# A long-convolution and LoRA kernel: the order of its first two steps rearranged, and no filler transposes ahead of the first convolution

## The chip, the cores and the metric

The kernel runs on one core of a Trainium2 chip. The metric is the device time of one execution in microseconds. The time before is the median of three runs, 426.86 us (426.54 to 429.42).

## The reference

Two layers, each added to its input, work on x of 32 batches, 64 heads and 1024 times, in f32. The first is a causal convolution over time: each head has a response K of 1024 values, the real part of a sum over 64 complex exponentials, and the layer's output is masked by a length of each batch. The second multiplies along the same axis of 1024 by a weight matrix, and adds a bias and a low-rank term whose first factor is one of five, chosen by an index of each batch.

```python
K = 2.0 * einsum('hn,hnl->hl', Ct, exp(dtA[:, :, None] * arange(L))).real   # per head
y = causal_convolution(x, K) + x * D[:, None]                               # in the reference by FFT of length 2 L
x = x + y * (arange(L) < length[:, None])[:, None, :]
base = einsum('bsi,oi->bso', x, weight) + bias
delta = einsum('bsr,or->bso', einsum('bsi,bir->bsr', x, lora_A[index]), lora_B)
out = x + base + delta * 0.5
```

(The second line is the FFT product of the reference in words.)

## The kernel before, in words

The 64 heads are worked in 16 steps of 4 heads, so 128 rows (4 heads by 32 batches) in each. Every f32 product is made from two rounded parts, a high and a low one, by three matmuls. A step g has these stages:

- The response of its four heads. VectorE's `phases(g)` (lines 649 to 675, six instructions in a chain) reduces the angles, with GpSimd's `phase_parts(g)` (L363 and L365) as a side input; ScalarE makes the sine (`waves`, L440) and the decay (`decays`, L434), which need two different activation tables; VectorE's `powers_of_w(g)` (L680 to L690) makes the matmul's operands, with `coef` last; TensorE's `sum_states(g)` (L985) sums them; VectorE's `responses(g)` (L700, L703) copies the result; `store_k(g)` (L281) writes it to a row buffer in DRAM, `k_rows`, and `load_t(g)` (L295) reads it back, shifted by one for each partition, as a Toeplitz block of 128 x 1024 for each head into `t_raw`.
- The blocks. ScalarE's `high_blocks(g, h)` (L454) rounds a head's block to its high part, VectorE's `low_blocks(g, h)` (L707) takes the rest.
- The input. TensorE's `transpose_x(g)` (L958), ScalarE's `evacuate_x` (L445, L448), and GpSimd's `low_u(g)` (L377, the low part of the input).
- `convolve(g, h)` (L961 to L979) on TensorE for each head, ScalarE's `copy_low_y(g, b)` (L460) and VectorE's `masked(g, b)` (L716 to L722) for two heads each, `residual` (L731), ScalarE's `high_x1` (L466), VectorE's `low_x1` (L736).
- The second layer: `second(g, j, part)` (L996, 24 matmuls of L992 to L994 in each of three parts; the first part also gives the low-rank factor), VectorE's `choose_ax(g)` (L741 to L750), TensorE's `transpose_ax(g)` (L1010), ScalarE's `evacuate_ax`, TensorE's `update(g, part)` (L1016), ScalarE's `finish` (L478), and the store.

The program of each engine is an order written out by hand; engines meet by semaphores alone. Steps 0 and 1 are written out one instruction after another; from step 1 on `pipeline` runs a common `step` function. In it TensorE does `second(g, j, 0)`, then `convolve(g + 1, 0)` and `(g + 1, 1)`, `transpose_ax(g)`, the other two convolutions, and the rest of step g. In step 1 `sum_states(3)` stands between `second(1, 1, 0)` and `convolve(2, 0)`. `transpose_ax(g)` also waits for `responses(g + 2)`.

Ahead of step 0 the eight blocks of 128 rows of the weight are loaded (`load_w`), transposed on TensorE (`transpose_w`, L1054 and L1057), and split in two parts. ScalarE's `high_w(ob)` (L517) makes the high part of each. The low part is made in two ways: for blocks 0, 1, 6 and 7 by VectorE's `low_w` (L894), for blocks 2 to 5 by TensorE's `leave_low` (L1075, it subtracts the high part in place) and ScalarE's `low_w` (L512). `has_low(ob)` makes TensorE wait until the low part has left PSUM. `W_LEFT_LOW` (line 36) says in which order ScalarE does this for blocks 2 to 5, so which count TensorE waits for. The blocks land in buffers that later serve other things (`w_raw`, line 141): 0 to 3 in `t_raw`, 4 and 5 in `w_in`, 6 in `out_sb`, 7 in `x_tok`.

`keep_busy(20)` (L1060) issues 20 transposes of the identity into PSUM columns that nothing reads; it stands between `leave_low(3)` and `convolve(0, 0)`.

SyncE issues nearly all DMAs, in one queue of its own order (from line 318), and waits in it: for x(0) ahead of block 2, for block 1 ahead of block 4, for block 2 ahead of x(1), and for block 3's transposes (`s_w_tr[GH - 1]`) and the zero padding of `k_rows` ahead of `load_t(0)`. `load_t(g)` also waits for `k_rows` of the step. GpSimd makes constants, then waits for `s_coef` (the operands of step 0's `sum_states`) and does `phase_parts(1)` and `phase_parts(2)`, four passes, and `low_u(0)` behind `phases(1)`.

Of the kernel before, what the change touches and what calls it, by code (L numbers as in the profile page):

```python
# [13 lines left out]
P = 128  # L14
B, H, L = 32, 64, 1024
N = 64
R, LABELERS = 32, 5
GH = 4
# [14 lines left out]
W_HIGH = [0, 1, 2, 3, 4, 5, 6, 7]  # L33
W_LOW = [0, 1, 6, 7]
W_LEFT = [2, 3, 4, 5]
W_LEFT_LOW = [2, 4, 3, 5]

MAGIC = 1.5 * 2.0 ** 23
MAGIC14 = 1.5 * 2.0 ** 9
# [18 lines left out]
def build(nc, x, length, labeler, log_dt, C, log_A_real, A_imag, D, weight, bias, lora_A, lora_B, out):  # L58
    with ExitStack() as ctx:
# [6 lines left out]
        def sem(name):  # L66
# [71 lines left out]
        a_raw = sb("a_raw", [P, NB, AR])  # L138

        w_in = sb("w_in", [P, 2, L])  # L140
        w_raw = [*(t_raw[:, i, :] for i in range(GH)), w_in[:, 0, :], w_in[:, 1, :],
                 out_sb[:, 1, :], x_tok[:, 0, :]]
        decay_1 = low_y[:, :, 0:GEN]

        p_out = ps("p_out", [P, 3, 512])
# [34 lines left out]
        s_a_in = sem("s_a_in")  # L180
# [102 lines left out]
        @block.sync  # L283
        def _(sp):
            def load_x(g, j):
                wait(sp, s_xtr, g - 1)
                for h in range(GH):
                    sp.dma_start(x_tok[h * B:(h + 1) * B, j, :], x[:, bass.ds(GH * g + h, 1), :]).then_inc(s_x_in[j], 16)

            def load_t(g):  # L290

                sp.wait_ge(s_k_dram, 16 * (g + 1))
                for h in range(GH):
                    wait(sp, s_tl, GH * (g - 1) + h + 1)
                    sp.dma_start(t_raw[:, h, :], bass.AP(k_dram, (GH * g + h) * ROW, [[1, P], [1, L]])).then_inc(s_t_in[h], 16)  # L295

            def store_out(g, j):
                if isinstance(g, int) and g == GROUPS - 1:
                    store_last(sp, 0, 0)
                    store_last(sp, 0, 1)  # L300
                else:
                    sp.wait_ge(s_out, 3 * g + 3)
                    for h in range(GH):
                        sp.dma_start(out[:, bass.ds(GH * g + h, 1), :], out_sb[h * B:(h + 1) * B, j, :]).then_inc(s_store[j], 16)

            def step(g, j, pair):
                if known(g + 2, 0, GROUPS):
                    load_t(g + 2)
                if known(g + 4, 0, GROUPS):
                    load_x(g + 4, j)  # L310
                if known(g + 3, 0, GROUPS):
                    store_k(sp, g + 3)
                store_out(g, j)

            def load_w(ob):
                sp.dma_start(w_raw[ob], weight[ob * P:(ob + 1) * P, :]).then_inc(s_w_in[ob], 16)

            sp.dma_start(rows_in[:, 0, 0, :], log_A_real).then_inc(s_lg_in, 16)
            sp.dma_start(rows_in[:, 1, 0, :], A_imag).then_inc(s_par_in, 16)
            sp.dma_start(c_in[:, 0, :, :], C).then_inc(s_c_in, 16)  # L320
            load_x(0, 0)
            load_w(0)
            load_w(1)
            sp.wait_ge(s_zero, 1)
            sp.dma_start(bass.AP(k_dram, L, [[ROW, H], [1, P]]), zeros[:, :]).then_inc(s_pad, 16)
            sp.dma_start(d_bc[:, :], D.partition_broadcast(NA)).then_inc(s_d_in, 16)
            sp.dma_start(bias_in[:, :], bias.rearrange("(k p) -> k p", p=P)).then_inc(s_bias_in, 16)
            sp.wait_ge(s_x_in[0], 16 * GH)
            load_w(2)
            load_w(3)  # L330
            sp.wait_ge(s_w_in[1], 16)
            load_w(4)
            sp.wait_ge(s_w_in[2], 16)
            load_x(1, 1)
            sp.wait_ge(s_pad, 16)
            sp.wait_ge(s_w_tr[GH - 1], 1)
            load_t(0)
            load_w(5)
            for r in range(LABELERS):
                sp.dma_start(a_raw[:, :, r * R:(r + 1) * R],  # L340
                             lora_A[r, :, :].rearrange("(k p) r -> p k r", p=P)).then_inc(s_a_in, 16)
            sp.dma_start(b_raw[:, :, :], lora_B.rearrange("(k p) r -> p k r", p=P)).then_inc(s_b_in, 16)
            load_t(1)
            load_w(6)
            load_w(7)
            load_x(3, 1)
            sp.wait_ge(s_w_tr[7], 1)
            load_x(2, 0)
            store_k(sp, 2)
            load_t(2)  # L350
            load_x(4, 0)
            store_k(sp, 3)
            store_out(0, 0)
            pipeline(sp, step)
            for j in range(2):
                sp.wait_ge(s_store[j], 16 * GH * (GROUPS // 2 + j))

        @block.gpsimd
        def _(pool):
# [55 lines left out]
            constant(nc.gpsimd.iota(five[:, :], [[1, LABELERS]], base=0, channel_multiplier=0, **exact))  # L415
            assert made[0] == CONSTANTS

            pool.wait_ge(s_coef, 1)
            phase_parts(1)
            phase_parts(2, turns_l_2)  # L420
            pool.wait_ge(s_phase, 2)
# [7 lines left out]
        def _(act):  # L429
# [7 lines left out]
            def waves(g):  # L437
                act.wait_ge(s_phase, g + 1)
                wait(act, s_ksum, g)
                nc.scalar.activation(wave[:, :, :], whole[:, :, :], ACT.Sin, scale=TWO_PI).then_inc(s_sin, 1)  # L440
# [9 lines left out]
            def high_blocks(g, h):  # L450

                act.wait_ge(s_t_in[h], 16 * (g + 1))
                wait(act, s_conv, GH * (g - 1) + h + 1)
                nc.scalar.activation(t_sb[:, h, 0, :], t_raw[:, h, ::-1], ACT.Copy).then_inc(s_th, 1)  # L454
# [53 lines left out]
            def low_w(ob):  # L508

                cols = slice(AR + ob * P, AR + (ob + 1) * P)  # L510
                act.wait_ge(s_w_left, W_LEFT.index(ob) + 1)
                nc.scalar.activation(wt_l[:, :, cols], p_w[ob], ACT.Copy).then_inc(s_w_la, 1)  # L512

            def high_w(ob):
                cols = slice(AR + ob * P, AR + (ob + 1) * P)
                act.wait_ge(s_w_tr[ob], 1)
                nc.scalar.activation(wt_h[:, :, cols], p_w[ob], ACT.Copy).then_inc(s_w_h, 1)  # L517
# [32 lines left out]
            low_w(2)  # L550
            high_blocks(0, 0)
            waves(1)
            high_blocks(0, 1)
            act.wait_ge(s_bias_tr, 1)
            nc.scalar.activation(bias_p[:, :], p_bias, ACT.Copy).then_inc(s_bias, 1)
# [2 lines left out]
            store_k(act, 1)  # L558
            low_w(4)
            high_blocks(0, 3)  # L560
            low_w(3)
            act.wait_ge(s_wave, 2)
            copy_low_y(0, 0)
            act.wait_ge(s_a_in, 16 * LABELERS)
# [13 lines left out]
            high_blocks(1, 1)  # L578
            high_w(6)
            high_blocks(1, 2)  # L580
            high_blocks(1, 3)
            copy_low_y(1, 0)
            high_w(7)
            evacuate_ax(0)
            decays(2)
            waves(2)
            copy_low_y(1, 1)
            finish(0, 0, 0, 0)
            high_x1(1, 1)
            finish(0, 0, 0, 1)  # L590
# [9 lines left out]
        def _(dve):  # L600
# [104 lines left out]
            def low_blocks(g, h):  # L705
                dve.wait_ge(s_th, GH * g + h + 1)
                V.tensor_tensor(t_sb[:, h, 1, :], t_raw[:, h, ::-1], t_sb[:, h, 0, :].bitcast(F32), ALU.subtract).then_inc(s_tl, 1)  # L707
# [224 lines left out]
            low_w(6)  # L932
            low_blocks(1, 2)
            low_blocks(1, 3)
            phases(2)
            powers_of_w(2)
            low_w(7)
            masked(1, 0)
            masked(1, 1)
            residual(1, 1)  # L940
# [10 lines left out]
        def _(pe):  # L951
# [154 lines left out]
            has_low(1)  # L1106
            transpose_w(4)
            leave_low(3)
            keep_busy(20)
            has_low(2)  # L1110
            convolve(0, 0)
            sum_states(1)
# [26 lines left out]
            convolve(1, 3)  # L1139
            update(0, 0)  # L1140
            has_low(7)
            second(0, 0, 1, lambda: sum_states(2))
            update(0, 1)
            transpose_x(2, 0, 2)
            second(0, 0, 2)
            update(0, 2)
            pipeline(pe, step)

# [20 lines left out]
```

## Time and profile before

| | us |
|---|---|
| median of 3 runs (lowest, highest) | 426.86 (426.54, 429.42) |
| the profiled execution's own time | 428.6 |
| its span in the trace | 426.5 |
| TensorE busy in the span | 400.1 (94%) |
| VectorE busy | 290.6 (68%) |
| ScalarE busy | 211.9 (50%) |
| GpSimd busy | 72.7 (17%) |

All times in the rows further down are microseconds from the start of the span; busy time is the time in which an engine had an instruction under way. PE is TensorE, DVE is VectorE, ACT is ScalarE, POOL is GpSimd, SPq is SyncE's queue. A number behind "L" is a line of the kernel. In brackets stands the idle time of the engine ahead of an instruction, and what released it. The granted clock is a share of full speed: 1.00 is 2.4 GHz, 0.50 is 1.2 GHz.

### The profile page before, as it was taken

How to read it: one execution, taken by the hardware profiler on the slowest of the kernel's cores; microseconds unless marked ns; L12 is line 12 of the kernel's file. 1: busy time of each engine (PE TensorE's matmuls, PEld its weight loads, DVE VectorE, ACT ScalarE, POOL GpSimd, SP SyncE). 2: the span in 40 equal slices, each digit the busy share in tenths (PEclk: the TensorE clock that was granted, in tenths of full speed). 3: DMA queues.
4: the chain of work that ended last, by engine and by line, in shares of the span. 5: the costliest groups of instructions: out<-in, count | busy, mean ns of one | idle time of the engine just before them, and what ended most of it. 6: DMA issues, size and time to landing. Idle time of an engine off the chain costs nothing.

```text
span 426.5 us, 7881 instructions
## 1 busy us (share of the span) xinstructions
PE 400.1 (94%) x2745; PEld 393.1 (92%) x2745; DVE 290.6 (68%) x574; ACT 211.9 (50%) x353; POOL 72.7 (17%) x69
## 2 busy tenths in 40 slices
PE   3388896999999999999999999999999999999996
PEld 2278795999999999999999999999999999999996
DVE  6966785697779676768678587867686776465410
ACT  2937763756364435717373635635381736143201
POOL 2050120421203030212121030302121200102000
PEclk9778996999999999999999999999999999999999
DMA  6449910755544436171625434362817152341011
GB/s 193 167 104 239 324 53 2 224 144 178 137 149 108 156 100 197 55 242 49 220 76 144 145 93 163 100 197 56 240 49 233 63 156 93 93 157 49 2 49 49
DMA packets 26069, 55.98 MB, mean 131 GB/s; under 512 B 12476, under 2 KB 12740, under 8 KB 26052
## 3 DMA queue, kind: packets, MB, share of 16 engines
q1 hardware_dynamic: 25152, 55.40, 43.3%
q10 hardware_dynamic: 900, 0.35, 0.3%
q8 instruction: 11, 0.18, 0.2%
q14 instruction: 6, 0.05, 0.0%
HBM read 47.05 MB, written 8.68 MB: 131 GB/s over the span
## 4 chain that ended last, share of the span: by engine, by line
PE 72%; DVE 2%; ACT 1%; issue 1%; DVEq 0%; ACTq 0%
PE p_out L992 14%; PE p_out L993 14%; PE p_out L994 14%; PE p_conv L976 10%; PE p_conv L978 8%; PE p_conv L973 3%; PE p_conv L974 3%; PE p_conv L958 2%; PE p_out L1016 2%; PE p_k L985 1%; ACT t_sb L454 1%; PE p_k L1010 1%; DVE t_sb L707 1%; ACT u L445 0%; ACT xt L448 0%
## 5 line engine op out<-in xcount | busy, mean ns | idle before, releaser
L992 PE MATMUL p_out<-wt_h,x_h 128*128 128x400 f32 (+1 forms) x384 | 133.9, 349 | 5.2 <-DVE wt_l L894 4.0
L993 PE MATMUL p_out<-wt_l,x_h 128*128 128x400 f32 (+1 forms) x384 | 132.3, 344 | 0.0
L994 PE MATMUL p_out<-wt_h,x_l 128*128 128x400 f32 (+1 forms) x384 | 131.7, 343 | 0.0
L978 PE MATMUL p_conv<-u,t_sb 128*128 128x256 f32 (+7 forms) x512 | 121.2, 252 | 0.0
L707 DVE TENSOR_TENSOR t_sb<-t_raw,t_sb 128x1024 fp32r<-128x1024 f32 x64 | 93.4, 1497 | 33.6 <-ACT t_sb L454 33.6
L978 PEld LDWEIGHTS p_conv<-u,t_sb 128*128 128x128 f32 x512 | 98.7, 193 | 0.0
L976 PE MATMUL p_conv<-u,t_sb 128*128 128x384 f32 (+5 forms) x384 | 91.8, 313 | 0.0
L992 PEld LDWEIGHTS p_out<-wt_h,x_h 128*128 128x128 f32 x384 | 72.9, 190 | 6.2 <-DVE wt_l L894 4.2
L377 POOL TENSOR_TENSOR u<-xt,u 128x1024 fp32r<-128x1024 f32 x16 | 38.4, 2401 | 212.1 <-ACT xt L448 208.5
L976 PEld LDWEIGHTS p_conv<-u,t_sb 128*128 128x128 f32 x384 | 73.6, 192 | 0.0
L993 PEld LDWEIGHTS p_out<-wt_l,x_h 128*128 128x128 f32 x384 | 72.9, 190 | 0.0
L994 PEld LDWEIGHTS p_out<-wt_h,x_l 128*128 128x128 f32 x384 | 72.8, 190 | 0.0
L454 ACT ACTIVATE t_sb<-t_raw 128x1024 fp32r<-128x1024 f32 x64 | 64.4, 1055 | 4.0 <-DMA t_raw<-k_rows 4.0
L460 ACT ACTIVATE low_y<-p_conv 128x384 f32<-128x384 f32 x32 | 15.5, 486 | 70.1 <-PE p_conv L978 67.7
L716 DVE TENSOR_TENSOR low_y<-p_conv,low_y 128x384 f32<-128x384 f32 x32 | 17.8, 557 | 36.8 <-ACT low_y L460 36.8
L973 PE MATMUL p_conv<-u,t_sb 128*128 128x256 f32 (+1 forms) x128 | 39.5, 309 | 2.7 <-DVE t_sb L707 2.7
L466 ACT ACTIVATE x_h<-x 128x512 fp32r<-128x512 f32 x32 | 19.5, 633 | 33.3 <-DVE x L731 33.3
L440 ACT ACTIVATE wave<-whole 128x384 f32<-128x384 f32 x16 | 8.4, 524 | 55.7 <-DVE whole L675 55.6
L974 PE MATMUL p_conv<-u,t_sb 128*128 128x256 f32 (+1 forms) x128 | 35.7, 279 | 0.0
L478 ACT ACTIVATE out_sb<-p_out 128x400 f32<-128x400 f32 (+1 forms) x48 | 21.4, 447 | 24.5 <-PE p_out L1016 24.5
L363 POOL TENSOR_TENSOR turns_l<-par,powers 128x384 f32<-128x384 f32 x15 | 13.5, 899 | 100.0 <-DVE turns_h L668 84.0
L973 PEld LDWEIGHTS p_conv<-u,t_sb 128*128 128x128 f32 x128 | 25.2, 197 | 3.1 <-issue 2.9
(165 smaller groups left out, 460.9 us busy)
## 6 DMA issues: line engine op xcount, KB each, us to landing
t_raw<-k_rows SPq DMA_DIRECT2D x64, 512.0 KB, 6.1
x_tok<-in_x SPq DMA_DIRECT2D x64, 128.0 KB, 2.5
out_x<-out_sb SPq DMA_DIRECT2D x60, 128.0 KB, 2.1
t_raw<-in_L_cond_weight SPq DMA_DIRECT2D x4, 512.0 KB, 4.7
w_in<-in_L_cond_weight SPq DMA_DIRECT2D x2, 512.0 KB, 6.4
a_raw<-in_L_cond_lora_A SPq DMA_DIRECT2D x5, 128.0 KB, 5.8
out_sb<-in_L_cond_weight SPq DMA_DIRECT2D x1, 512.0 KB, 8.5
x_tok<-in_L_cond_weight SPq DMA_DIRECT2D x1, 512.0 KB, 9.8
```

Source lines behind the costliest of these rows:

```text
L377: nc.gpsimd.tensor_tensor(by_head(1), xt[:, j, :, :].rearrange("p k (h b) -> p h k b", h=GH), by_head(0).bitcast(F32), ALU.subtract).then_ ...
L454: nc.scalar.activation(t_sb[:, h, 0, :], t_raw[:, h, ::-1], ACT.Copy).then_inc(s_th, 1)
L466: nc.scalar.activation(x1_h[:, j, half, :], x1[:, half, :], ACT.Copy).then_inc(s_x1h, 1)
L478: nc.scalar.activation(out_sb[:, j, at + skip - AR:at + n - AR], p_out[:, part, skip:n], ACT.Copy).then_inc(s_out, 1)
L707: V.tensor_tensor(t_sb[:, h, 1, :], t_raw[:, h, ::-1], t_sb[:, h, 0, :].bitcast(F32), ALU.subtract).then_inc(s_tl, 1)
L973: T.matmul(o, t_h, u_h, start=(d == 0), stop=False)
L974: T.matmul(o, t_h, u_l, start=False, stop=False)
L976: T.matmul(both[:, :, (d - 2) * B:], t_h, u[:, h, :, 0:n], start=False, stop=False, skip_group_check=True)
L978: last = T.matmul(o, t_l, u_h, start=False, stop=(d == NB - 1))
L992: T.matmul(o, xh, wt_h[:, k, cols], start=(k == 0), stop=False)
L993: T.matmul(o, xh, wt_l[:, k, cols], start=False, stop=False)
L994: return T.matmul(o, xl, wt_h[:, k, cols], start=False, stop=(part == 0 and k == NB - 1))
```

## The change

SyncE's first loads are put in another order: three waits go, weight block 5 and three of the five lora_A loads come ahead of `load_t(0)`, which now waits for the transposes of block 2; three weight blocks land in other buffers, so that `t_raw`'s fourth part is free from the start, and block 7, in block 3's buffer, waits for block 3's transposes. x(2) waits for block 6's transposes in place of block 7's. GpSimd's first `phase_parts` wait for `s_k_d` (the end of `responses(0)`) in place of `s_coef`. ScalarE makes the low part of block 3 ahead of that of block 4, between the sine of step 1 and the second filter block; `high_w(7)` moves ahead of `high_blocks(1, 3)`, and `copy_low_y(1, 1)` ahead of `waves(2)`. VectorE's `low_w(7)` moves ahead of `phases(2)`. TensorE's `keep_busy(20)` goes, and `sum_states(2)` moves from `second(0, 0, 1)` to `second(0, 0, 2)`.

```diff
@@ -33,7 +33,7 @@
 W_HIGH = [0, 1, 2, 3, 4, 5, 6, 7]
 W_LOW = [0, 1, 6, 7]
 W_LEFT = [2, 3, 4, 5]
-W_LEFT_LOW = [2, 4, 3, 5]
+W_LEFT_LOW = [2, 3, 4, 5]
 
 MAGIC = 1.5 * 2.0 ** 23
 MAGIC14 = 1.5 * 2.0 ** 9
@@ -138,8 +138,8 @@
         a_raw = sb("a_raw", [P, NB, AR])
 
         w_in = sb("w_in", [P, 2, L])
-        w_raw = [*(t_raw[:, i, :] for i in range(GH)), w_in[:, 0, :], w_in[:, 1, :],
-                 out_sb[:, 1, :], x_tok[:, 0, :]]
+        w_raw = [*(t_raw[:, i, :] for i in range(3)), w_in[:, 0, :], w_in[:, 1, :],
+                 out_sb[:, 1, :], x_tok[:, 0, :], w_in[:, 0, :]]
         decay_1 = low_y[:, :, 0:GEN]
 
         p_out = ps("p_out", [P, 3, 512])
@@ -312,6 +312,11 @@
                     store_k(sp, g + 3)
                 store_out(g, j)
 
+            def load_a(first, end):
+                for i in range(first, end):
+                    sp.dma_start(a_raw[:, :, i * R:(i + 1) * R],
+                                 lora_A[i, :, :].rearrange("(k p) r -> p k r", p=P)).then_inc(s_a_in, 16)
+
             def load_w(ob):
                 sp.dma_start(w_raw[ob], weight[ob * P:(ob + 1) * P, :]).then_inc(s_w_in[ob], 16)
 
@@ -325,26 +330,23 @@
             sp.dma_start(bass.AP(k_dram, L, [[ROW, H], [1, P]]), zeros[:, :]).then_inc(s_pad, 16)
             sp.dma_start(d_bc[:, :], D.partition_broadcast(NA)).then_inc(s_d_in, 16)
             sp.dma_start(bias_in[:, :], bias.rearrange("(k p) -> k p", p=P)).then_inc(s_bias_in, 16)
-            sp.wait_ge(s_x_in[0], 16 * GH)
             load_w(2)
             load_w(3)
-            sp.wait_ge(s_w_in[1], 16)
             load_w(4)
-            sp.wait_ge(s_w_in[2], 16)
             load_x(1, 1)
+            load_w(5)
+            load_a(0, 3)
             sp.wait_ge(s_pad, 16)
-            sp.wait_ge(s_w_tr[GH - 1], 1)
+            sp.wait_ge(s_w_tr[2], 1)
             load_t(0)
-            load_w(5)
-            for r in range(LABELERS):
-                sp.dma_start(a_raw[:, :, r * R:(r + 1) * R],
-                             lora_A[r, :, :].rearrange("(k p) r -> p k r", p=P)).then_inc(s_a_in, 16)
+            load_w(6)
+            load_a(3, LABELERS)
             sp.dma_start(b_raw[:, :, :], lora_B.rearrange("(k p) r -> p k r", p=P)).then_inc(s_b_in, 16)
             load_t(1)
-            load_w(6)
+            sp.wait_ge(s_w_tr[3], 1)
             load_w(7)
             load_x(3, 1)
-            sp.wait_ge(s_w_tr[7], 1)
+            sp.wait_ge(s_w_tr[6], 1)
             load_x(2, 0)
             store_k(sp, 2)
             load_t(2)
@@ -415,7 +417,7 @@
             constant(nc.gpsimd.iota(five[:, :], [[1, LABELERS]], base=0, channel_multiplier=0, **exact))
             assert made[0] == CONSTANTS
 
-            pool.wait_ge(s_coef, 1)
+            pool.wait_ge(s_k_d, 1)
             phase_parts(1)
             phase_parts(2, turns_l_2)
             pool.wait_ge(s_phase, 2)
@@ -550,6 +552,7 @@
             low_w(2)
             high_blocks(0, 0)
             waves(1)
+            low_w(3)
             high_blocks(0, 1)
             act.wait_ge(s_bias_tr, 1)
             nc.scalar.activation(bias_p[:, :], p_bias, ACT.Copy).then_inc(s_bias, 1)
@@ -558,7 +561,6 @@
             store_k(act, 1)
             low_w(4)
             high_blocks(0, 3)
-            low_w(3)
             act.wait_ge(s_wave, 2)
             copy_low_y(0, 0)
             act.wait_ge(s_a_in, 16 * LABELERS)
@@ -578,13 +580,13 @@
             high_blocks(1, 1)
             high_w(6)
             high_blocks(1, 2)
+            high_w(7)
             high_blocks(1, 3)
             copy_low_y(1, 0)
-            high_w(7)
             evacuate_ax(0)
             decays(2)
+            copy_low_y(1, 1)
             waves(2)
-            copy_low_y(1, 1)
             finish(0, 0, 0, 0)
             high_x1(1, 1)
             finish(0, 0, 0, 1)
@@ -932,9 +934,9 @@
             low_w(6)
             low_blocks(1, 2)
             low_blocks(1, 3)
+            low_w(7)
             phases(2)
             powers_of_w(2)
-            low_w(7)
             masked(1, 0)
             masked(1, 1)
             residual(1, 1)
@@ -1106,7 +1108,6 @@
             has_low(1)
             transpose_w(4)
             leave_low(3)
-            keep_busy(20)
             has_low(2)
             convolve(0, 0)
             sum_states(1)
@@ -1139,10 +1140,10 @@
             convolve(1, 3)
             update(0, 0)
             has_low(7)
-            second(0, 0, 1, lambda: sum_states(2))
+            second(0, 0, 1)
             update(0, 1)
             transpose_x(2, 0, 2)
-            second(0, 0, 2)
+            second(0, 0, 2, lambda: sum_states(2))
             update(0, 2)
             pipeline(pe, step)
 
```

## Rows read from the trace of the kernel before

**Rows 1.** Busy time in a stretch: us, then PE, PEld, DVE, ACT, POOL, clock, DMA, GB/s.
```profile
100.00:426.00 326.00, 322.82 (x2226) 319.25 (x2224) 216.90 (x374) 153.13 (x256) 52.23 (x33) 1.00 0.40 120
```
**Rows 2.** Timeline of PE, 20 to 34 us: start, length, instruction, [idle before].
```profile
22.53 1.27 PE L1054 MATMUL p_conv<-ident,t_raw 128*128 128x128 f32 x5
...
27.75 0.72 PE L1075 MATMUL p_out<-wt_h,minus 128*128 128x512 f32 x2
28.30 2.35 PE L1063 MATMUL p_k<-ident 128*128 128x128 f32 x20
33.35 0.55 PE L973 MATMUL p_conv<-u,t_sb 128*128 128x256 f32 x1 [2.70 <-DVE t_sb L707]
```
**Rows 3.** Timeline of PE, 68 to 115 us.
```profile
68.92 0.70 PE L992 MATMUL p_out<-wt_h,x_h 128*128 128x400 f32 x1 [4.02 <-DVE wt_l L894]
...
74.18 0.44 PE L985 MATMUL p_k<-wave,coef 128*32 128x32 f32 x8
...
76.47 1.03 PE L958 MATMUL p_conv<-ident,x_tok 128*128 128x128 f32 x8
77.26 0.43 PE L992 MATMUL p_out<-wt_h,x_h 128*128 128x400 f32 x1
...
81.73 0.34 PE L1016 MATMUL p_out<-b,ax4t 128*128 128x400 f32 x1
...
86.18 0.44 PE L985 MATMUL p_k<-wave,coef 128*32 128x32 f32 x8
...
90.83 0.33 PE L1010 MATMUL p_k<-ident,ax 128*128 128x128 f32 x1
...
114.78 0.30 PE L1010 MATMUL p_k<-ident,ax 128*128 128x128 f32 x1 [0.25 <-DVE ax L750]
```
**Rows 4.** Busy time in slices of 1 us; the third number from the end is the clock.
```profile
33.00:34.00 1.00, 0.65 (x3) 0.68 (x4) 0.97 (x4) 1.00 (x3) 0.00 (x0) 0.56 1.05 430
...
36.00:37.00 1.00, 1.00 (x8) 1.00 (x7) 0.00 (x0) 0.00 (x0) 0.00 (x0) 0.74 1.30 197
...
67.00:68.00 1.00, 0.00 (x0) 0.00 (x0) 0.96 (x4) 0.00 (x0) 0.00 (x0) 0.62 0.00 0
...
74.00:75.00 1.00, 1.00 (x11) 0.78 (x11) 0.31 (x2) 0.00 (x0) 0.00 (x0) 0.96 0.00 0
```
**Rows 5.** Timeline of SP's queue: the four loads of load_t(0).
```profile
26.50 1.84 SPq L295 DMA_DIRECT2D t_raw<-k_rows  x4
```
**Rows 6.** Timeline of DVE, 21 to 28 us.
```profile
21.89 0.95 DVE L703 TENSOR_TENSOR k_raw<-k_raw,d 32x4 f32<-32x4 f32 x1
...
25.18 0.54 DVE L656 TENSOR_TENSOR turns_h<-par,powers 128x384 f32<-128x384 f32 x1
...
27.72 0.56 DVE L675 TENSOR_TENSOR whole<-turns_h,whole 128x384 f32<-128x384 f32 x1
```
**Rows 7.** Timeline of DVE, 69 to 85 us.
```profile
69.45 0.55 DVE L722 TENSOR_TENSOR x<-low_y,mask 128x384 f32<-128x384 f32 x1
...
74.97 0.15 DVE L703 TENSOR_TENSOR k_raw<-k_raw,d 32x4 f32<-32x4 f32 x1
...
84.14 0.29 DVE L690 TENSOR_TENSOR coef<-by_re,by_im 128x128 f32<-128x128 f32 x1
```
**Rows 8.** DMA issues by line, 20 to 45 us: KB each, median us to landing.
```profile
k_rows<-k_raw ACTq DMA_DIRECT2D x2, 16.0 KB, 2.1
```
**Rows 9.** Timeline of ACT: high_blocks(0, 0).
```profile
30.89 1.06 ACT L454 ACTIVATE t_sb<-t_raw 128x1024 fp32r<-128x1024 f32 x1 [2.49 <-DMA t_raw<-k_rows]
```
**Rows 10.** Timeline of POOL, 20 to 31 us.
```profile
20.92 0.83 POOL L363 TENSOR_TENSOR turns_l<-par,powers 128x384 f32<-128x384 f32 x1 [15.95 <-DVE coef L690]
...
23.69 1.00 POOL L365 TENSOR_TENSOR turns_l<-turns_l,offset 128x384 f32<-128x384 f32 x1
28.36 2.36 POOL L377 TENSOR_TENSOR u<-xt,u 128x1024 fp32r<-128x1024 f32 x1 [3.68 <-DVE whole L675]
```
**Rows 11.** Line L707 over the whole run: ns min/median/max, first and last start.
```profile
L707 DVE TENSOR_TENSOR t_sb<-t_raw,t_sb x64: 1206/1220/2600, 32.0 to 388.8; 128x1024 fp32r<-128x1024 f32 x64
```

## The prediction

> **What bounds the kernel now.** I read the busy time by stretch first. From 100 us to the end TensorE is busy 322.8 of 326 us at the full granted clock [rows 1], so there only what TensorE computes, or the time at which it gets there, can move the end. The change leaves the matmuls of the loop alone; what it can win lies ahead of 100 us, and each microsecond by which TensorE enters the loop earlier comes off the end. The TensorE timeline of the start shows the first large hole: twenty filler transposes end at 30.65 (28.30 and 2.35), then TensorE idles 2.70 us for the first convolution at 33.35, released by VectorE's low part of the filter blocks [rows 2]. The timeline of the next steps shows the second: 4.02 us ahead of 68.92, where second(0, 0, 1) waits for the low part of the last weight block; behind it the only idle at a step's turn is 0.25 us at 114.78 [rows 3]. Each hole costs twice. With TensorE idle since 30.65 the granted clock fell from 1.00 to 0.50 (2.4 to 1.2 GHz) at 33.1, since the slice 33 to 34 has a mean of 0.56; with TensorE idle since 64.9 it fell at 67.2 (0.62). It rose again at 36.5 (0.74) and 74.1 (0.96) [rows 4]: 3.2 and 5.2 us behind the first matmul, at half speed, so 1.6 and 2.6 us of work lost.
>
> The sum is made against the profiled execution's own 428.6 us (span 426.5 and 2.1 around it). The median of the runs is 426.86; I carry the difference over to the median.
>
> **Part 1, SyncE's order and the first filter blocks.** Three waits go, so weight blocks 2 to 4 and x(1) are issued earlier, block 5 and three lora_A loads come ahead of load_t(0), and load_t(0) waits for the transposes of block 2 instead of 3. Nothing computes from the early loads before 20 us, so they gain nothing themselves. The lora_A issues I take as hidden: SyncE has nothing else to do between about 11 us and the wait for block 2; were they not through by then, load_t(0) would be late by the rest. Today load_t(0) is issued at 26.50 [rows 5], behind block 3's transposes. Block 2's end at 22.53 + 1.27 = 23.8 [rows 2]. The other condition is k_rows in DRAM: its store follows VectorE's L703, which takes 0.95 us at 21.89 [rows 6], while GpSimd's L365 runs; at 74.97 it takes 0.15 [rows 7]. With GpSimd now waiting for s_k_d it ends at 22.05 instead of 22.84, and with 2.1 us to landing [rows 8] k_rows is there at 24.2. So load_t(0) moves from 26.50 to 24.25, by 2.25 us. ScalarE began on the first block 4.4 us after the issue, at 30.89 [rows 9]; now at 28.65.
>
> It doesn't all arrive. GpSimd's four passes start 0.14 us behind their release, at 22.2 instead of 20.92, 1.26 later, and end at 24.69 + 1.26 = 25.95 [rows 10], while VectorE's phases(1) moves 0.79 earlier, from 25.18 to 24.4 [rows 6]. Today the two don't overlap. Low bound of the price: none, and phases(1) ends at 27.5 (28.28 today). High bound: they exclude each other. The low-block lines say so: 1.22 us in the median, at most 2.60 [rows 11], and L703 above ended with L365. Then phases(1)'s first step waits to 24.87, GpSimd's last pass to 25.3 and ends at 26.2, and the five steps left (25.75 to 28.28 today, an estimate from rows 6) end at 28.7. I take this end, as the rows are of the same two engines. low_u(0), behind phases(1), runs 28.8 to 31.15 (2.36 us today [rows 10]), and VectorE's first low block, ready at 29.7, waits for that too: 31.15 + 1.1 = 32.2, first convolution at 32.35 instead of 33.35. Gain 1.0; at the other bound low_u(0) ends at 29.95, the convolution starts at 31.2, gain 2.1. The Trainium skill (SBUF — State Buffer, section "SBUF: two separate sides") calls the port pair that VectorE and GpSimd share an exclusive lock, held for a whole instruction: by it the gain is 1.0, without it 2.1. The 2.60 us row agrees with it.
>
> **Part 2, no filler.** The twenty transposes lie ahead of a hole of 2.70 us, so leaving them out frees no time. TensorE now idles from 27.75 + 0.72 = 28.47 to 32.35, 3.9 us instead of 2.70 [rows 2]. The rows give 1.6 us lost after a hole of 2.70 and 2.6 after one of 4.02 [rows 2 to 4]. The second is nearer in length, but two holes make no curve: I take the middle, 2.1, which is 0.5 more than today, and keep 0 and 1.0 more as bounds. From the first convolution to second(0, 0, 0) work and tail are the same, so the start comes out 1.0 - 0.5 = 0.5 us earlier.
>
> **Part 3, ScalarE's low_w(3) ahead of high_blocks(0, 1), and W_LEFT_LOW.** One ScalarE pass of 1.0 us stands earlier, one fewer behind. The second filter block is then ready some 32 us, when VectorE is still at the first; TensorE needs it after 36. Nothing gained or lost; without that cover 1.0 us lost.
>
> **Part 4, high_w(7) and low_w(7) ahead of phases(2), sum_states(2) one part later.** In today's times (the shift of the start apart): block 7's transposes end about 58.3, high_w(7) runs to 59.4, high_blocks(1, 3) to 60.4, VectorE's low block to 61.6, still ahead of convolve(1, 3) at 62.4, and low_w(7) is done near 62.8. So second(0, 0, 1) starts at 64.75 instead of 68.92, at full clock: 4.2 us of waiting and 2.6 of slow clock are gone. What is late next? The chain through VectorE. The sine of step 2 now comes behind copy_low_y(1, 1), which waits for convolve(1, 3); masked(1, 0) comes out 0.45 us earlier, ending at 69.55 instead of 70.0 [rows 7]. transpose_x(2) waits for that. Then 0.8 us for it (76.47 to 77.26) and 15 of the 24 matmuls of a part (77.26 to 81.73 is 4.47, so 2.8): sum_states(2) starts at 73.25 instead of 74.18 [rows 3], only 0.93 us earlier, since it was moved one part back. Behind it on VectorE stand responses(2) (its end is L703 at 74.97 today), low_x1(1), phases(3), powers_of_w(3) to the coef at 84.14 + 0.29 [rows 7], the four low blocks, responses(3) and choose_ax(1): all move by 0.93, and by no more. TensorE ends update(0, 2) at 75.5 and second(1, 1, 0) (81.9 to 86.18 today [rows 3]) at 79.75, and stands there until coef(3) at 83.5, then for the low block until 84.75 (84.43 - 0.93 + 1.22 [rows 7, 11]). The hole of 4 us has moved one step on. Convolutions (2, 0) and (2, 1) take 4.3 us at full clock; with 2.1 us lost as above they end at 91.15, where transpose_ax(1) stood at 90.83 [rows 3]: 0.3 us later than today. Bounds: 0.95 earlier if the clock holds (choose_ax(1) then sets it, at 89.9), 0.8 later with 2.6 lost. With VectorE 0.93 ahead, the 0.25 us of idling at 114.78 goes: 0.25 gained.
>
> **Sum.** 1.0 - 0.5 - 0.3 + 0.25 = 0.45 us earlier: the profiled 428.6 goes to 428.15, the median 426.86 to 426.4.
>
> **The rivals.** A is the forecast: the hole moves from second(0, 0, 1) to step 1, and the start gains half a microsecond: 426.4.
>
> B, the start pays in full: GpSimd and VectorE don't collide, the convolution starts at 31.2 behind a hole of 2.7 like today's, and no clock is lost beyond today's: 2.1 - 0.3 + 0.25 = 2.05, 424.8. For it: no row of today has phase steps beside GpSimd's passes at the start. Against it: the low block of 2.60 us.
>
> C, the clock holds in both holes: the slices show it at 1.00 until 33.1 with TensorE idle for 2.4 us, so a convolution at 31.2 could start before a fall; 2.1 + 1.6 + 0.95 + 0.25 = 4.9, 422.0. Against it: both holes of today lost it.
>
> D, slower: the missing filler decides. The clock is at 1.2 GHz when convolve(0, 0) begins and stays there as after the longer hole: 1.0 - 1.0 = 0 at the start, 0.8 lost in step 1, and the 0.25 at 114.78 not regained: 427.7. It decides from the point where the slow stretch behind 32.35 lasts over 5.2 us (3.2 and twice the 1.0 gained). The Trainium skill (TensorE: Matmul & The Clock Gate, section "Why this matters for your kernels") advises against long idle gaps between bursts of matmuls, and the missing filler makes one longer. The falls at 33.1 and 67.2 agree with it.
>
> E, slower: the lora_A loads hold up load_t(0), each microsecond beyond 24.25 for one of the end; with 3 us, 429.4. Against it: over 12 us of SyncE's time for them.
>
> **How the numbers follow.** A 0.55, B 0.17, C 0.07, D 0.16, E 0.05. Predicted 426.4. The range reaches from B with the clock of step 1 kept (2.1 + 0.95 + 0.25 = 3.3 earlier, 423.5) to D with 0.7 of E, 428.4. About 1% (4.3 us) is what a measurement of this kernel can tell from no change: only C and the far end of E reach it. Faster 0.08, same 0.86, slower 0.06.
>
> **What would show it.** Right: load_t(0) issued near 24.3; L703 at 0.15; a step of phases(1) stretched beside GpSimd; a first low block of about 2.4 us; no idle ahead of second(0, 0, 1); and 3 to 5 us of idling between second(1, 1, 0) and convolve(2, 0), with a granted clock of 0.50 behind it. Wrong: transpose_ax(1) 2 us or more ahead of 90.83, a first convolution before 31.5, or no fall of the clock in step 1.

## The result, and the profile after

The changed kernel takes 435.51 us (median of 4 runs, 434.79 to 437.31) against 426.7 us before: 1.0181 times the time, 95% interval 1.013 to 1.0232. It is 8.8 us slower. Its profiled execution has a span of 432.7 us, 6.2 more than before. In the runs further down a median is over all executions of a kernel, and a ratio leaves out those more than 1.5% above the kernel's fastest (three of ten in sum2_back, six of ten in first_filler). Each group of runs has its own executions of the kernel before beside it, with medians of 426.81 to 428.07 us, and its ratios are to these.

The moves that were forecast are in the trace, but one of them costs far more than was reckoned. First the start. SyncE's timeline shows load_t(0) at 23.87 where it stood at 26.50 [rows 5]; VectorE's L703 is L705 now and takes 0.15 us where it took 0.95 [rows 6]. Timeline of SP, of DVE and of POOL in the changed kernel:

```profile
23.87 1.77 SPq L295 DMA_DIRECT2D t_raw<-k_rows  x4
```
```profile
21.88 0.15 DVE L705 TENSOR_TENSOR k_raw<-k_raw,d 32x4 f32<-32x4 f32 x1
...
24.22 0.67 DVE L907 CAST len_f<-len_i 128x32 f32<-128x32 int32 x1
...
25.45 1.05 DVE L663 TENSOR_SCALAR whole<-turns_h 128x384 f32<-128x384 f32 x1
...
29.19 2.98 DVE L709 TENSOR_TENSOR t_sb<-t_raw,t_sb 128x1024 fp32r<-128x1024 f32 x1 [0.52 <-ACT t_sb L456]
```
```profile
24.04 0.82 POOL L365 TENSOR_TENSOR turns_l<-par,powers 128x384 f32<-128x384 f32 x1
24.93 1.35 POOL L367 TENSOR_TENSOR turns_l<-turns_l,offset 128x384 f32<-128x384 f32 x1
28.75 2.33 POOL L379 TENSOR_TENSOR u<-xt,u 128x1024 fp32r<-128x1024 f32 x1 [2.47 <-DVE whole L677]
```

Compare the last two listings by their times: a start and a length give the end. The second phase step (L663) takes 1.05 us while GpSimd's last pass runs to 26.28; the first low block (L709) has been under way since 29.19 and ends at 32.17, 1.09 behind low_u(0)'s end at 31.08: an instruction of 1.22 us that lasts 2.98. So 2.6 us of earlier loading become 1.03 of an earlier convolution (32.32, was 33.35 [rows 2]).

Then the moved hole. Timeline of PE in the kernel before and, below it, in the changed kernel:

```profile
49.61 0.42 PE L992 MATMUL p_out<-wt_h,x_h 128*128 128x384 f32 x1 [1.17 <-DVE x_l L736]
...
60.29 0.36 PE L973 MATMUL p_conv<-u,t_sb 128*128 128x256 f32 x1
...
62.42 0.36 PE L973 MATMUL p_conv<-u,t_sb 128*128 128x256 f32 x1
...
86.55 0.39 PE L973 MATMUL p_conv<-u,t_sb 128*128 128x256 f32 x1
...
99.83 0.35 PE L1016 MATMUL p_out<-b,ax4t 128*128 128x400 f32 x1
```
```profile
48.69 0.42 PE L994 MATMUL p_out<-wt_h,x_h 128*128 128x384 f32 x1 [1.17 <-DVE x_l L738]
...
82.91 0.44 PE L987 MATMUL p_k<-wave,coef 128*32 128x32 f32 x8 [3.65 <-DVE coef L692]
84.09 0.55 PE L975 MATMUL p_conv<-u,t_sb 128*128 128x256 f32 x1 [0.74 <-issue]
...
88.08 0.56 PE L975 MATMUL p_conv<-u,t_sb 128*128 128x256 f32 x1
...
92.08 0.47 PE L1012 MATMUL p_k<-ident,ax 128*128 128x128 f32 x1
...
100.21 0.53 PE L1018 MATMUL p_out<-b,ax4t 128*128 128x224 f32 x1
100.54 0.56 PE L994 MATMUL p_out<-wt_h,x_h 128*128 128x400 f32 x1
...
106.60 0.35 PE L1018 MATMUL p_out<-b,ax4t 128*128 128x400 f32 x1
```

The 4.02 us ahead of second(0, 0, 1) [rows 3] are gone, and 3.65 us stand ahead of sum_states(3). Behind it convolve(2, 0) starts at 84.09 and the next at 88.08: 3.99 us for one convolution, and so on to 100.21. Busy time by stretch in the changed kernel, the third number from the end being the granted clock:

```profile
83.00:84.00 1.00, 0.34 (x8) 0.23 (x8) 1.00 (x2) 1.00 (x2) 0.00 (x0) 0.87 1.01 188
87.00:100.00 13.00, 13.00 (x62) 13.00 (x61) 7.81 (x20) 3.00 (x7) 2.20 (x2) 0.50 0.64 204
104.00:105.00 1.00, 1.00 (x7) 1.00 (x6) 0.98 (x2) 1.00 (x2) 0.00 (x0) 0.89 0.00 0
```

The clock fell at 83.7 and rose at 104.2: 20.5 us at 1.2 GHz, with TensorE busy all the time from 84. The stretches of before were 3.4 and 6.8 us long [rows 4]. A convolution takes 2.13 us at 2.4 GHz (60.29 to 62.42 in the trace of before), so four of them and transpose_ax lose 7.5 us, and the first matmuls of second(1, 1, 1) 1.65 more (eleven of them at 0.333 us from start to start instead of 0.182): 9.2 us. The two traces give the same directly: from convolve(2, 0) to update(1, 1) TensorE takes 22.51 us (84.09 to 106.60) where it took 13.28 (86.55 to 99.83).

The sum closes: 0.9 us gained at the start (second(0, 0, 0) at 48.69, was 49.61), and 9.2 of slow clock against the 2.1 reckoned. With all else as forecast that is the forecast's 0.45 us earlier, 0.4 more at the start, and 7.1 later: -0.45 - 0.4 + 7.1 = 6.25 us, against 6.2 between the two spans.

### The profile page after: what moved, and what is told of

It reads as the page before. It is cut to its first block, busy times and chain, and to the rows that moved or that the text cites. A ratio compares the mean times of both kernels' runs of the same rounds, so it can differ in the third digit from the quotient of the medians.

```text
span 432.7 us, 7841 instructions
## 1 busy us (share of the span) xinstructions
PE 404.1 (93%) x2725; PEld 397.3 (92%) x2725; DVE 292.8 (68%) x574; ACT 212.1 (49%) x353; POOL 72.9 (17%) x69
## 4 chain that ended last, share of the span: by engine, by line
PE 84%; DVE 2%; ACT 1%; issue 1%; DVEq 0%; ACTq 0%
PE p_out L994 16%; PE p_out L995 15%; PE p_out L996 15%; PE p_conv L978 13%; PE p_conv L980 10%; PE p_conv L975 4%; PE p_conv L976 3%; PE p_conv L960 3%; PE p_out L1018 2%; PE p_k L987 1%; PE p_k L1012 1%; DVE x_l L738 0%; ACT L436 0%; ACT L442 0%; DVE wave L682 0%
## 5 line engine op out<-in xcount | busy, mean ns | idle before, releaser
L980 PE MATMUL p_conv<-u,t_sb 128*128 128x256 f32 (+7 forms) x512 | 125.6, 259 | 0.0
L709 DVE TENSOR_TENSOR t_sb<-t_raw,t_sb 128x1024 fp32r<-128x1024 f32 x64 | 95.2, 1523 | 33.7 <-ACT t_sb L456 33.7
L980 PEld LDWEIGHTS p_conv<-u,t_sb 128*128 128x128 f32 x512 | 103.7, 202 | 0.0
L978 PE MATMUL p_conv<-u,t_sb 128*128 128x384 f32 (+5 forms) x384 | 96.7, 324 | 0.0
L978 PEld LDWEIGHTS p_conv<-u,t_sb 128*128 128x128 f32 x384 | 77.3, 201 | 0.0
L975 PE MATMUL p_conv<-u,t_sb 128*128 128x256 f32 (+1 forms) x128 | 40.6, 317 | 4.9 <-DVE t_sb L709 4.2
L976 PE MATMUL p_conv<-u,t_sb 128*128 128x256 f32 (+1 forms) x128 | 36.8, 288 | 0.0
L468 ACT ACTIVATE x_h<-x 128x512 fp32r<-128x512 f32 x32 | 19.5, 633 | 31.2 <-DVE x L733 31.2
L975 PEld LDWEIGHTS p_conv<-u,t_sb 128*128 128x128 f32 x128 | 26.3, 206 | 5.5 <-issue 5.4
```

The lines of the kernel that those rows point to most:

```text
L468: nc.scalar.activation(x1_h[:, j, half, :], x1[:, half, :], ACT.Copy).then_inc(s_x1h, 1)
L975: T.matmul(o, t_h, u_h, start=(d == 0), stop=False)
L976: T.matmul(o, t_h, u_l, start=False, stop=False)
L978: T.matmul(both[:, :, (d - 2) * B:], t_h, u[:, h, :, 0:n], start=False, stop=False, skip_group_check=True)
L980: last = T.matmul(o, t_l, u_h, start=False, stop=(d == NB - 1))
```

## The experiments

Theory 1: the loss is the slow clock behind the moved hole. Rivals: the missing filler ahead of the first convolution (theory 2), and, within theory 1, a clock that stays low for its time whatever TensorE does (1b) against one that the convolutions at 1.2 GHz don't bring back (1a).

**fill_hole**: fillers in the hole of step 1.

```diff
+                    keep_busy(28)
                     sum_states(3)
```

> The changed kernel with 28 filler transposes (3.3 us at 0.1175 each) ahead of sum_states(3), in the hole of step 1. Theory 1 (the loss is the slow clock behind that hole: 20.3 us at 1.2 GHz, 10.2 us of work): the granted clock stays at 1.00 from 79 to 105 us, transpose_ax(1) comes at about 89.2, set by choose_ax(1), and the time is about 425 us. Theory 2 (the loss has to do with the missing filler ahead of the first convolution): no change, 435 us. If the hole's own length is the loss and not the clock behind it: 435 us too, as nothing useful starts earlier.

Measured 429.57 us (428.43 to 431.34 in 10 runs), ratio 1.004 (1.0016 to 1.0063): 6 us below the changed kernel's median. The profile, timeline of PE and one stretch by busy time:

```profile
81.65 3.22 PE L1066 MATMUL p_k<-ident 128*128 128x128 f32 x28
85.48 0.44 PE L987 MATMUL p_k<-wave,coef 128*32 128x32 f32 x8 [0.61 <-DVE coef L692]
86.66 0.36 PE L975 MATMUL p_conv<-u,t_sb 128*128 128x256 f32 x1 [0.74 <-issue]
91.64 0.30 PE L1012 MATMUL p_k<-ident,ax 128*128 128x128 f32 x1 [0.57 <-DVE ax L752]
```
```profile
31.00:32.00 1.00, 0.00 (x0) 0.00 (x0) 1.00 (x1) 1.00 (x3) 0.11 (x1) 0.60 1.01 414
41.00:42.00 1.00, 1.00 (x9) 1.00 (x9) 0.93 (x3) 0.10 (x1) 0.00 (x0) 0.78 0.96 205
77.00:106.00 29.00, 27.05 (x199) 26.28 (x198) 23.03 (x43) 17.13 (x29) 7.06 (x6) 1.00 0.71 201
```

From 77 to 106 us the clock is 1.00, and from convolve(2, 0) to transpose_ax(1) it is 4.98 us instead of 7.99: theory 1 holds for step 1. The 425 us expected were missed by 4.6, and the last listing shows where in the profiled execution: in it the first hole cost a stretch of 10.2 us (31.2 to 41.4, through convolve(0, 0) to (0, 3)) where the changed kernel's profile had 3.4, and second(0, 0, 0) starts at 51.24 instead of 48.69. So the first hole costs slow clock too, and not the same amount in each execution.

**fill_after**: fillers behind the hole, so that the clock falls first.

```diff
                     sum_states(3)
+                    pe.wait_ge(s_xt, 3)
+                    pe.wait_ge(s_cm, 4)
+                    for _ in range(20):
+                        T.transpose(p_conv[:, 0, 0:P], ident[:, :], ident[:, :])
```

> The changed kernel with 20 filler transposes behind the hole, between sum_states(3) and convolve(2, 0), so that the hole stays and the clock falls as before. Theory 1a (the convolutions, run at 1.2 GHz, are what doesn't bring the clock back, and dense transposes do): the fillers take about 4.3 us at half speed, the clock rises near their end, and of the 10.2 us lost some 9 come back for 3.5 us paid: 429 to 431 us. Theory 1b (behind such a hole the clock stays low for some 20 us whatever TensorE does): the convolutions are still slow and stand 3.5 us later: 439 us.

Measured 431.95 us (431.06 to 434.04), ratio 1.01 (1.0042 to 1.0159). The profile's clock falls at 85.0, as in the changed kernel in the hole ahead of sum_states(3). Timeline of PE and busy time by stretch:

```profile
86.58 4.53 PE L1028 MATMUL p_conv<-ident 128*128 128x128 f32 x20
90.76 0.56 PE L975 MATMUL p_conv<-u,t_sb 128*128 128x256 f32 x1
```
```profile
85.00:86.00 1.00, 0.00 (x0) 0.00 (x0) 0.93 (x5) 1.00 (x2) 0.00 (x0) 0.51 1.06 410
91.00:92.00 1.00, 1.00 (x7) 1.00 (x7) 0.90 (x4) 1.00 (x1) 0.00 (x0) 0.58 0.10 16
```

It is back at 91.8, 6.8 us later instead of 20.5: that is 5.3 us behind the first of the transposes and 1.1 us into convolve(2, 0), and from there the convolutions run at 2.4 GHz. That speaks for 1a and against 1b, whose 439 us is 5 us above the slowest of the four executions: behind the same hole only the kind of work is another. It is one trace, though, and convolutions can bring the clock back too: behind the first hole of the kernel before they did in 3.2 us [rows 2, 4]. (This execution too had 10.2 us of slow clock at the first hole, which puts it above the 431.)

**sum2_back**: sum_states(2) back in second(0, 0, 1).

```diff
-            second(0, 0, 1)
+            second(0, 0, 1, lambda: sum_states(2))
...
-            second(0, 0, 2, lambda: sum_states(2))
+            second(0, 0, 2)
```

> The changed kernel with sum_states(2) back in second(0, 0, 1). Theory 1: sum_states(2) runs at about 67.6 instead of 72.6, responses(2) directly behind residual at 71.3 instead of 73.1, and coef(3) comes 1.9 us earlier, near 81.0; TensorE reaches sum_states(3) near 80, so the hole shrinks from 3.6 to about 1 us, the clock holds, and the time is about 423 us. Theory 2 (first filler): 435 us.

Measured 431.38 us, where about 423 were expected, with executions from 425.07 to 432.56; ratio 1.0042 (0.9992 to 1.0093). The profiled one is that of 425.07 (PE's timeline):

```profile
81.02 0.44 PE L987 MATMUL p_k<-wave,coef 128*32 128x32 f32 x8 [1.27 <-DVE coef L692]
82.20 0.36 PE L975 MATMUL p_conv<-u,t_sb 128*128 128x256 f32 x1 [0.74 <-issue]
87.18 0.30 PE L1012 MATMUL p_k<-ident,ax 128*128 128x128 f32 x1 [0.57 <-DVE ax L752]
```

The hole shrinks to 1.27 us as reckoned, coef(3) comes 1.9 us earlier and the clock is held. But the time differs from execution to execution: the mean granted clock of the executions is 0.982 at 425.07 and 425.38, 0.972 at 428.13 and 429.63, and 0.963 or 0.964 in the six from 431.35 on. Over spans of 423 to 430 us these are some 15, 24 and 31 us at 0.50. The one profile, of the shortest, places 5.6 and 3.4 of them from 20 us on; where the others had theirs no trace shows.

**first_filler**: the filler back, nothing else.

```diff
             leave_low(3)
+            keep_busy(20)
             has_low(2)
```

> The changed kernel with keep_busy(20) back ahead of convolve(0, 0). Theory 1: the hole at the start shrinks from 4.2 to about 1.9 us and convolve(0, 0) runs at full clock, 1.5 us gained there; step 1 is as before with a clock of 0.50 for some 20 us: 434 us. Theory 2 (the missing filler is the loss): 427 us or less.

Measured 432.83 us (425.82 to 434.90), ratio 0.9991 (0.993 to 1.0052), the ratio over the four executions up to 431.24. Timeline of PE and busy time by stretch in its profile:

```profile
32.34 0.35 PE L975 MATMUL p_conv<-u,t_sb 128*128 128x256 f32 x1 [1.95 <-DVE t_sb L709]
...
85.60 0.55 PE L975 MATMUL p_conv<-u,t_sb 128*128 128x256 f32 x1 [0.55 <-issue]
```
```profile
39.00:40.00 1.00, 1.00 (x8) 1.00 (x7) 0.06 (x1) 0.91 (x1) 0.00 (x0) 0.73 0.21 78
97.00:98.00 1.00, 1.00 (x8) 1.00 (x8) 0.92 (x3) 0.00 (x0) 0.00 (x0) 0.71 0.98 340
```

The profiled execution has a span of 430.5 us and a first hole of 1.95 us, and still the clock fell at 32.7 and came back at 39.5, so the 1.5 us expected at the start weren't there. In step 1 it was low for 13.7 us and came back at 97.6, while convolutions ran. Twenty fillers don't reach to the convolution, and their worth depends on the execution. The ten executions don't decide between the theories: six took 432.5 us or more, near the 434 of theory 1, but three took 425.82 to 427.37, near the 427 of theory 2, at mean clocks of 0.979 to 0.988. At 0.988 about 10 us of the span are at 0.50, and in the trace of both_fill further down (0.987) that much lies ahead of 28 us; so in the shortest of them little of it can lie behind the moved hole. The changed kernel's eight executions show no such case (434.33 us at the lowest). No run fills only the first hole of the changed kernel right up to the convolution.

**part4_undone** and **part4_only**: the changed kernel with the orders of high_w(7), low_w(7), copy_low_y(1, 1) and sum_states(2) as before, and the kernel before with these orders alone.

The edit of part4_only (that of part4_undone is its reverse, made in the changed kernel):

```diff
             high_blocks(1, 2)
+            high_w(7)
             high_blocks(1, 3)
             copy_low_y(1, 0)
-            high_w(7)
...
+            copy_low_y(1, 1)
             waves(2)
-            copy_low_y(1, 1)
...
+            low_w(7)
             phases(2)
             powers_of_w(2)
-            low_w(7)
...
-            second(0, 0, 1, lambda: sum_states(2))
+            second(0, 0, 1)
...
-            second(0, 0, 2)
+            second(0, 0, 2, lambda: sum_states(2))
```

> The changed kernel with part 4 undone: high_w(7), low_w(7), copy_low_y(1, 1) and sum_states(2) where they were before. Theory 1 (a hole followed by convolutions costs a long slow clock, one followed by the 400-column matmuls a short one): the hole of 4 us is back ahead of second(0, 0, 1), the clock is back some 5 us behind it, and with the start 0.9 us earlier the time is 426 to 428 us; up to 4 us more in executions whose first hole has a slow stretch of 9 us, as fill_hole's. Theory 2 (the loss lies in parts 1 to 3 or the first filler): 433 to 435 us.

> The kernel before with part 4 alone, the first filler and SyncE's old order kept. Theory 1: no idle ahead of second(0, 0, 1), a hole of some 3.6 us ahead of sum_states(3), a granted clock of 0.50 through the convolutions behind it, and 433 to 437 us. Theory 2: 427 us or less.

part4_only measured 435.19 us (433.58 to 435.64), ratio 1.0195 (1.0172 to 1.0217); part4_undone 431.16 us (428.23 to 432.16), ratio 1.0091 (1.0059 to 1.0123). Part 4 alone makes a loss as large as that of the whole change. The timeline of PE in part4_only, and two stretches by busy time:

```profile
81.78 0.44 PE L985 MATMUL p_k<-wave,coef 128*32 128x32 f32 x8 [3.66 <-DVE coef L690]
82.96 0.55 PE L973 MATMUL p_conv<-u,t_sb 128*128 128x256 f32 x1 [0.74 <-issue]
...
90.95 0.47 PE L1010 MATMUL p_k<-ident,ax 128*128 128x128 f32 x1
```
```profile
82.00:83.00 1.00, 0.26 (x8) 0.17 (x5) 1.00 (x2) 1.00 (x2) 0.00 (x0) 0.65 1.04 197
102.00:103.00 1.00, 1.00 (x5) 0.99 (x5) 0.84 (x2) 1.00 (x3) 0.00 (x0) 0.61 0.00 0
```

It is the picture of the changed kernel, with 20.5 us at 0.50 (82.3 to 102.8), though the first filler is there and the first convolution in this execution kept the clock. Parts 1 to 3 alone, which leave the filler out, cost about 1% too: more than the 426 to 428 expected, and within the reserve that the expectation named. So the two losses don't add up to that of the whole change (1.0181). That the second one is the first hole's shows in part4_undone_fill below.

**both_fill**, **both_fill_sum2**, **part4_undone_fill**, **before_fill**: fillers that reach to the first convolution (34, in the kernel before 42 for 20). The first has 28 in the hole of step 1 as well; the second has sum_states(2) back and 12 there; the third has part 4 undone. The edit of the first:

```diff
             leave_low(3)
+            keep_busy(34)
             has_low(2)
...
+                    keep_busy(28)
                     sum_states(3)
```

> The changed kernel with 34 filler transposes ahead of the first convolution (4.0 us, so to about 32.1) and 28 in the hole of step 1. Theory 1: from 26 us on the clock is 1.00, convolve(0, 0) takes 2.2 us, second(0, 0, 0) comes at about 47.2 and transpose_ax(1) at about 87.6; 425 us, and the executions differ by less than 1.5 us, as no hole is left for the clock to fall in. If the spread of the executions has another cause, they differ by 4 to 7 us as those of the kernel before do.

> The same with sum_states(2) back in second(0, 0, 1), and 12 fillers in what is left of the hole of step 1 (1.3 us in the run with sum_states(2) back). Theory 1: transpose_ax(1) at about 85.7, 423 us, again with a spread below 1.5 us.

> Part 4 undone, and 34 fillers ahead of the first convolution. Theory 1: the first slow stretch goes, second(0, 0, 0) comes at about 47.1 as with both holes filled, the hole ahead of second(0, 0, 1) stays with about 5 us of slow clock; 426 us, with 1.5 us of spread. If parts 1 to 3 themselves cost time, 428 us or more.

> The kernel before with 42 fillers instead of 20, so that they reach to the first convolution (28.3 to 33.2). Theory 1: convolve(0, 0) takes 2.2 us instead of 3.7, the start comes 1.5 us earlier than in the profile of before, and the slower executions of before lose their first slow stretch: 425 to 427 us. If the filler is worth nothing (as the forecast had it but for 0.5 us): no change.

| kernel | median (lowest, highest), us | ratio to before (95%) |
|---|---|---|
| both_fill | 425.43 (425.40, 425.93) | 0.9967 (0.9955 to 0.9978) |
| both_fill_sum2 | 424.56 (424.45, 424.83) | 0.9941 (0.992 to 0.9963) |
| part4_undone_fill | 425.79 (425.34, 426.25) | 0.9938 (0.9898 to 0.9979) |
| before_fill | 426.38 (425.47, 427.61) | 0.9956 (0.9914 to 0.9998) |

The timeline of PE and the busy time from 28 us on in both_fill:

```profile
28.41 3.88 PE L1066 MATMUL p_k<-ident 128*128 128x128 f32 x34
...
87.86 0.30 PE L1012 MATMUL p_k<-ident,ax 128*128 128x128 f32 x1 [0.91 <-DVE ax L752]
```
```profile
28.00:125.00 97.00, 92.45 (x683) 89.56 (x683) 74.26 (x131) 59.95 (x93) 18.54 (x13) 1.00 0.51 153
```

From 28 us on the clock is never at 0.50, transpose_ax(1) comes at 87.86 (87.6 expected), and the seven executions lie within 0.53 us, where the eleven of the kernel before in the same group spread over 1.8. In the group of part4_undone_fill and before_fill the kernel before spread over 6.2 us, these two over 0.9 and 2.1. both_fill_sum2 missed its 423 us by 1.6, with transpose_ax(1) at 85.86 as expected (85.7). With fillers in both holes the arrangement that lost 8.8 us is 1.4 us faster than before. part4_undone_fill shows that parts 1 to 3 cost nothing themselves: with 34 fillers the 431.16 become 425.79. before_fill says what a longer filler would have been worth in the kernel before: 0.4%, at the edge of its interval.

**after_again**: the changed kernel beside these.

> The changed kernel itself beside the others, for the share of its executions. Theory 1: mean granted clock 0.955 to 0.965 and 434 to 437 us in most; an execution whose two slow stretches are both short would come near 427.

Measured 436.62 us (434.33 to 437.25), as expected, ratio 1.017 (1.0083 to 1.0258). The first stretch of its profile is 6.8 us long, the second 20.5 again (84.8 to 105.2).

**pool_early**: both_fill_sum2 with GpSimd's wait as before.

```diff
-            pool.wait_ge(s_k_d, 1)
+            pool.wait_ge(s_coef, 1)
             phase_parts(1)
```

> The kernel with both holes filled and sum_states(2) back, and GpSimd's first passes waiting for s_coef again as before. If the meeting of GpSimd's passes with VectorE's phases(1) is what held the first low block back: k_rows lands 0.8 us later and load_t(0) goes out at about 24.9, L703 takes 0.95 us again, but phases(1) runs unstretched, low_u(0) ends at about 30.8 and the first low block 0.3 us earlier: convolve(0, 0) near 32.0 and 424.3 us. If instead the early k_rows is what counts: 0.8 us later, 425.4 us.

Measured 424.45 us (423.90 to 424.48), ratio 0.9891 (0.9813 to 0.9968). VectorE's timeline in it:

```profile
21.84 0.96 DVE L705 TENSOR_TENSOR k_raw<-k_raw,d 32x4 f32<-32x4 f32 x1
...
24.99 0.16 DVE L907 CAST len_f<-len_i 128x32 f32<-128x32 int32 x1
...
25.71 0.36 DVE L663 TENSOR_SCALAR whole<-turns_h 128x384 f32<-128x384 f32 x1
...
29.63 2.16 DVE L709 TENSOR_TENSOR t_sb<-t_raw,t_sb 128x1024 fp32r<-128x1024 f32 x1 [1.39 <-ACT t_sb L456]
```

load_t(0) goes out at 24.39, 0.5 later than with the new wait (24.9 was expected), L705 pays its 0.96 again, phases(1) runs unstretched, and the low block, still stretched to 2.16, ends at 31.79 instead of 32.21 in both_fill_sum2: second(0, 0, 0) starts at 46.89 instead of 47.13. So the new GpSimd wait took the collision off an instruction that leads to load_t(0), where it cost 0.5 us that the path could spare, and put it on phases(1), and so on low_u(0), for which the first low block waits. The rows show that; the difference in time from both_fill_sum2, 0.1 us between two groups of runs, is too small to show it. It is the lowest median of all the versions.

## Why the prediction was wrong

- **What bounds the kernel, and the order of events**: right. The trace of the changed kernel has sum_states(2) at 72.61, sum_states(3), which waits for coef(3), at 82.91, convolve(2, 0) at 84.09; forecast, less the 0.9 us of the start, 72.35, 82.6 and 83.85.
- **Part 1**: right, with its high bound: gain 1.0 forecast, 1.03 in the trace, through the collision of the two engines. The first low block ended 1.09 us behind low_u(0) in the changed kernel, and again in both_fill_sum2 and pool_early, whenever it had started. The Trainium skill (SBUF — State Buffer, section "SBUF: two separate sides") calls the port pair that they share an exclusive lock, held for a whole instruction. The 2.98 us agrees with a wait for low_u(0)'s whole instruction.
- **Part 2**: the middle of the two losses, 2.1 us, is a number that no execution need show. Behind the first hole traces have 0 to 10.2 us of slow clock. In the changed kernel's own profile the stretch was 3.4 us as before, which is luck: with part 4 undone the kernel takes 431.16 us without a filler and 425.79 with 34.
- **Part 3**: right; convolve(0, 1) starts at 37.06 without idling.
- **Part 4, the step that failed**: "with 2.1 us lost as above they end at 91.15". The moved hole was forecast, with its place (79.75 to 83.5, less 0.9; measured 79.26 to 82.91) and the fall of the clock. Its price was the middle of the two of before, 1.6 and 2.6 us, as if a hole of so many microseconds had a price wherever it lies. In these traces the price went with what TensorE does behind the hole, and with the execution: the second layer's matmuls brought the clock back in 5.2 us, the dense transposes of fill_after in 5.3, while the convolutions of step 2 ran on at 1.2 GHz for 12 us in first_filler and for all of their 16 in the changed kernel. 9.2 us were lost where 2.1 stood, and the bound of 2.6 was wrong with it. The term is short by 7.1 us; without that the span would have come out 0.9 us shorter than before.
- **Rival D** (the missing filler and a longer slow stretch) had the sign, and a cause that is real but not the one that decided here: with part 4 undone and the filler missing the time is 431.16, beyond D's 427.7; part 4 alone gives 435.19. The Trainium skill (TensorE: Matmul & The Clock Gate, section "Why this matters for your kernels") advises against long idle gaps between bursts of matmuls. The falls of the clock at the holes of 4.20 and 3.65 us in the changed kernel agree; but it also fell at a hole of 1.95 us (first_filler), and held through one of 2.44 (part4_only).
- **The chances**: 0.06 for slower by over 1%. The trace of before held nothing on convolutions behind a long hole except one stretch of 3.2 us, and one is too few to bound a cost with. The three runs of before also differed by 2.9 us, and in later runs of it the time goes with the mean granted clock (0.983 or 0.984 up to 427.6 us, 0.967 to 0.975 from 428 on). The prediction took the slow stretches of one execution as fixed.

What stays open is why the slow stretch behind the first hole lasts 3.4 us in one execution and 10.2 in another, and that behind the second 13.7 to 20.5, or hardly at all. The rows tell the stretches, not what decides.

## What to carry to other kernels

When an edit moves an idle gap of TensorE, look at what stands behind the gap in its new place: a gap of about 4 us cost 2.6 us of work ahead of the second layer's matmuls and 9.2 ahead of the convolutions. A filler should reach to the next real work: here 20 transposes that end 2 to 3 us short left the spread, 34 that reach it took it away. And a wait shifted for one engine's sake (GpSimd's here) is to be checked against the instruction that the shifted work will now meet.

## What the hardware did that was not expected

- The granted clock stayed at 0.50 for 20.5 us (83.7 to 104.2) with TensorE busy without a break for the last 20.1 of them, and for as long in two other profiles (part4_only, after_again), until the matmuls of second(1, 1, 1).
- The spread of the executions, up to 6.2 us in the kernel before and 7.5 in sum2_back, goes with the clock: the mean granted clocks are 0.967 to 0.984 in the one and 0.963 to 0.982 in the other, the low ones in the longer executions. It is 0.4 to 0.6 us in the three kernels with both holes filled.
- The conversion of 32 integers a row (L907), 0.16 us alone (pool_early, 24.99), took 0.67 us beside GpSimd's pass of 24.04 to 24.86 in the changed kernel: so small an instruction was held up too.
